# New instruction orders in the last part of an eight-core attention, experts and linear-attention kernel, and two rotations moved to VectorE

**Profile.** The page is one execution under the profiler, slowest core; times in us unless marked ns, Lnnn a source line. Parts: engine busy times, 40 slices in busy tenths (PEclk is TensorE's granted clock), DMA queues, the critical chain, the costliest instruction groups (busy, mean ns, idle before and its releaser), DMA issues. The chain is left out here.

```text
span 579.4 us, 10814 instructions; the slowest of 8 cores (574.4 to 579.4 us)
## 1 busy us (share of the span) xinstructions
PE 504.2 (87%) x4272; PEld 291.3 (50%) x4272; DVE 430.4 (74%) x631; ACT 303.8 (52%) x460; POOL 351.4 (61%) x247
## 2 busy tenths in 40 slices
PE   2699999788988999699999999999766899999875
PEld 1588777333434444234344244443425577876653
DVE  5775495798899788768778885866179889988545
ACT  2264231675776767467767567589562333332211
POOL 3140374399799999997489591987230246666620
PEclk9998899898999999989999899999997999999878
DMA  7927903801500815101808500000121820100001
GB/s 202 289 79 229 259 1 127 178 6 31 154 1 2 205 32 111 74 1 49 189 2 220 182 1 2 1 2 1 49 61 35 252 78 19 37 2 1 0 0 37
DMA packets 30168, 46.38 MB, mean 80 GB/s; under 512 B 5059, under 2 KB 17347, under 8 KB 30118
## 3 DMA queue, kind: packets, MB, share of 16 engines
q1 hardware_dynamic: 28822, 43.46, 27.6%
q10 hardware_dynamic: 1296, 2.23, 1.1%
HBM read 33.61 MB, written 12.06 MB: 79 GB/s over the span
## 5 line engine op out<-in xcount | busy, mean ns | idle before, releaser
L692 DVE TENSOR_REDUCE nm<-score 128x2 f32<-128x1024 f32 (+3 forms) x140 | 151.1, 1110 | 35.6 <-PE score L676 24.1
L1312 ACT ACTIVATE plain<-score 128x1024 f32<-128x1024 f32 (+1 forms) x112 | 97.5, 903 | 32.5 <-PE score L1104 16.9
L1366 POOL TENSOR_TENSOR base<-base,plain 128x2048 f32<-128x2048 f32 x22 | 99.6, 4527 | 16.0 <-PE acc L1122 10.0
L1104 PE MATMUL score<-q,k 48*128 48x512 bf16 (+7 forms) x768 | 90.0, 332 | 8.2 <-DVE nm L692 3.2
L1164 DVE TENSOR_TENSOR base<-base,plain 128x1536 f32<-128x1536 f32 (+1 forms) x30 | 64.6, 2155 | 11.4 <-ACT plain L1312 5.9
L1312 ACT ACTIVATE base<-score 128x1024 f32<-128x1024 f32 x48 | 48.7, 1027 | 18.5 <-PE score L664 12.1
L676 PE MATMUL score<-k,q 48*128 48x512 bf16 (+3 forms) x336 | 49.8, 337 | 7.7 <-DVE nm L692 3.7
L1122 PE MATMUL acc<-plain,vg 128*32 128x512 f32 (+3 forms) x576 | 51.2, 464 | 3.2 <-ACT plain L1312 3.2
L1104 PEld LDWEIGHTS score<-q,k 48*128 48x128 bf16 (+1 forms) x768 | 27.0, 95 | 48.6 <-DVE nm L692 17.7
L1468 POOL TENSOR_TENSOR m_rstd<-m_rstd,m_half 128x1 f32<-128x1 f32 x10 | 6.4, 636 | 49.6 <-DVE m_rstd L1464 49.6
L676 PEld LDWEIGHTS score<-k,q 48*128 48x128 bf16 x336 | 14.3, 95 | 40.3 <-DVE nm L692 15.4
(11 more groups left out here) (301 smaller groups left out, 1205.0 us busy)
## 6 DMA issues: line engine op xcount, KB each, us to landing
q<-piece_scratch SPq DMA_DIRECT2D x32, 192.0 KB, 4.2
k<-piece_scratch SPq DMA_DIRECT2D x32, 192.0 KB, 5.6
piece_scratch<-n_pieces SPq DMA_DIRECT2D x12, 256.0 KB, 3.5
piece_scratch<-raws SPq DMA_DIRECT2D x6, 512.0 KB, 4.0
raws<-in_W_in SPq DMA_DIRECT2D x4, 768.0 KB, 10.3
q<-in_query SPq DMA_DIRECT2D x8, 256.0 KB, 5.1
v_scratch<-ys ACTq DMA_DIRECT2D x8, 256.0 KB, 3.9
vg<-v_scratch SPq DMA_DIRECT2D x4, 512.0 KB, 7.2
```

The costliest lines, as they stand in the source:

```text
L692: return vec.tensor_reduce(out, src, AX.X, ALU.max, negate=True)
L1104: mm = nc.tensor.matmul(banks[odd][:, y], plane(key, fine)[rows_of[odd], first // 2, j * P:(j + 1) * P], plane(q, fine)[rows_of[odd], firs ...
L1312: nc.scalar.activation(tile_of(n, v)[:, heads[0]:heads[-1] + 1, t0:HALF].rearrange("p (a b) t -> p b a t", b=2), score[k % RING][:, :, 0:e ...
L1366: nc.gpsimd.tensor_tensor(total, total, tile_of(n, v)[:, :, t0:HALF], ALU.add)\
```

**Timings so far.**

| | before |
|---|---|
| time, median of 3 runs | 579.4 us (579.31 to 609.77) |
| time of the profiled execution | 581.22 us |
| its span, slowest core (574.4 to 579.4 over the cores) | 579.4 us |
| PE, busy in the span | 504.2 us (87%) |
| DVE, busy | 430.4 us (74%) |
| ACT, busy | 303.8 us (52%) |
| POOL, busy | 351.4 us (61%) |
| window 470 to 500 us, PE / DVE busy | 29.74 / 27.93 us |
| window 540 to 560 us, PE / DVE busy | 14.99 / 8.02 us |
| granted clock of TensorE, 490 to 500, 540 to 550, 550 to 560 us | 1.00, 0.83, 0.74 |

**Task.**

```python
def _L0_ffn_ref(x, router_w, down_w, up_w):
    logits = jnp.einsum('bth,eh->bte', x, router_w)
    weights = jax.nn.softmax(logits, axis=-1)
    top_w, top_idx = jax.lax.top_k(weights, K)          # K = 2 of 8 experts
    topk_mask = jnp.sum(jax.nn.one_hot(top_idx, E, dtype=x.dtype), axis=-2)
    gate = weights * topk_mask
    h = jnp.einsum('bth,eih->beti', x, down_w)          # 16 inner units each
    expert_out = jnp.einsum('beti,ehi->beth', _silu(h), up_w)
    return jnp.einsum('beth,bte->bth', expert_out, gate)

def _L0_attn_b_ref(X, ln_w, ln_b, W_in, b_in, W_out, b_out):
    h = _layernorm(X, ln_w, ln_b)
    Q, K, V = jnp.split(h @ W_in + b_in, 3, axis=-1)
    Q = _rope_half(Q)                                   # rotates the left half of the columns
    K = _rope_half(K)
    A = jnp.sum(_cos_sim(K) * V, axis=-2)               # one row per sequence
    return (A[:, None, :] * Q) @ W_out + b_out + X

x = x + attn_a(layernorm(x))          # x is (2, 1024, 512), float32
x = x + ffn(layernorm(x))
x = x + attn_b(layernorm(x))
return x + ffn(layernorm(x))
```

**Change tried.**

`PREP` and `ORDER` get new orders. `ORDER` now has seven lists for each engine: steps 0 to 2, 3 to 7, one each for 8, 9, 10 and 11, and one for 12 and later. In the preparation the weight parts `hw6` and `hw8` go from GpSimd to ScalarE, `lw0` goes from the preparation to step 0 on VectorE, `lw3` from step 0 into the preparation, `lw10` from step 1 to step 2. The rotation of the last key tile (`krotl`, step 10) and of the second own query tile (`qrotl`, step 10) are on VectorE, with a scratch area in `summed[:, 1]`; the others stay on GpSimd. `OUT_AT` is written with numbers and has the same values.

```diff
--- before.py
+++ after.py
@@ -1424,7 +1424,7 @@
 OWN_AT = NT + 4
 OWN_H_AT, OWN_PROJECT_AT, OWN_Q_AT = (NT - 2, NT + 2), (NT, NT + 2), (NT + 1, NT + 3)
 
-OUT_AT = {NT: (0,), NT + 1: (1, 2), NT + 2: (3,)}
+OUT_AT = {8: (0,), 9: (1, 2), 10: (3,)}
 
 
 class Experts:
@@ -1569,14 +1569,53 @@
         return [slice(0, E)] if t < TT - 1 else [slice(0, E // 2), slice(E // 2, E)]
 
 
-PREP = {'pe': "turn low00 low10 low01 low11 square0 bias0 bias1 bias2 bias3 square1", 'dve': "lw0 wol0 lw9 lw7 wol1 lw1 lnbb lw11 fix0 lw2 wol2 wol3 lw5 fix1 newton0 newton1 rest newton2 newton3 addb", 'act': "onb onat woh0 woh1 hw9 hw3 hw7 hw2 woh2 hw0 hw1 woh3 filt0 filt1 root0 hw10 root1 round table", 'pool': "hw5 hw11 hw8 hw4 start hw6"}
-LOW_AT = {0: (6, 8, 3), 1: (4, 10), 2: ()}
-ORDER = {'pe': ("k out h2 turnx down0 outt gat down oproj up v", "out turnx oh h2 gat outt down0 down up k oq oproj v", "turnx oh oprod h2 turnl downl gat down up k oproj v cols oq"), 'dve': ("rest addx lw sum top stats norm tri norm2 gate keep", "addx htl ohtl top rest kv sum stats kadd gate norm norm2 qadd vadd keep", "aql htl addx top gatel sum stats ohtl kadd norm gate norm2 kv keep qadd vadd acol lowout"), 'act': ("round n1t gat uph exps grown", "n1t hth gat ohth round exps sq grown", "n1t hth ohth n1tl expsl gat wout exps sq qt grown aqh"), 'pool': ("rstd rr", "rstd summed rr krot keep", "rstd keep rr krot summed qrot")}
+PREP = {
+    'pe': "turn low00 low01 low10 low11 square0 bias0 square1 bias1 bias2 bias3",
+    'dve': "wol0 lw9 lw7 wol1 lw1 lnbb lw11 lw3 fix0 lw2 wol2 wol3 lw5 fix1 newton0 newton1 rest newton2 newton3 addb",
+    'act': "onb onat woh0 woh1 hw9 hw7 hw3 hw0 hw1 hw2 woh2 filt0 filt1 hw8 woh3 root0 root1 round hw10 table hw6",
+    'pool': "hw11 hw5 hw4 start"}
+LOW_AT = {0: (0, 6, 8), 1: (4,), 2: (10,)}
+ORDER = {
+    'pe': (
+        "h2 k out turnx v down0 outt gat down oproj up",
+        "turnx out outt down0 oh h2 gat oq down up k oproj v",
+        "turnx oh h2 gat down up k oproj v",
+        "turnx h2 gat up k down v oq",
+        "turnx oh gat down up h2 k oproj v",
+        "oq turnx gat cols down up",
+        "oprod turnl downl gat down up turnx"),
+    'dve': (
+        "rest addx lw sum top stats norm norm2 tri gate keep",
+        "addx top ohtl htl sum rest kv stats gate norm kadd norm2 vadd qadd keep",
+        "htl kv addx ohtl sum top stats kadd gate norm2 qadd keep norm vadd lowout",
+        "htl top sum stats kadd addx gate norm2 norm kv keep vadd lowout",
+        "htl addx top stats ohtl norm gate kadd norm2 sum kv krotl keep qadd qrotl vadd lowout",
+        "addx top gate keep norm sum stats kv norm2 lowout acol",
+        "aql addx top gatel sum norm gate lowout"),
+    'act': (
+        "round n1t gat uph exps grown",
+        "n1t hth gat ohth round exps sq grown",
+        "n1t hth ohth gat wout exps sq grown",
+        "gat n1t hth wout sq qt exps grown",
+        "n1t wout hth ohth exps grown sq gat",
+        "sq n1t qt gat wout grown exps aqh",
+        "n1t n1tl gat expsl wout exps"),
+    'pool': (
+        "rstd rr",
+        "summed rstd rr krot keep",
+        "keep rstd rr krot summed qrot",
+        "keep rr summed krot rstd",
+        "rstd keep rr krot summed qrot",
+        "rr rstd krot summed keep",
+        "rstd")}
+
+
+STEPS_FROM = (3, NT, NT + 1, NT + 2, NT + 3, NT + 4)
 
 
 def step_order(engine, s):
 
-    return ORDER[engine][0 if s < 3 else 1 if s < NT else 2].split()
+    return ORDER[engine][sum(s >= first for first in STEPS_FROM)].split()
 
 
 def numbered(order):
@@ -1667,6 +1706,16 @@
         def wide(t):
             return b0 if t == TT - 1 else bw
         block = ctx.enter_context(nc.Block())
+
+        def rotate(eng, ops, swap, i, x, table, n, chain):
+
+            ch = Chain(eng, chain, n, 3)
+            left = x[:, i, 0:NROPE]
+            pairs = left.rearrange("p (n two) -> p n two", two=2)[:, :, ::-1]
+            swp = swap.rearrange("p (n two) -> p n two", two=2)
+            ch.link(ops.tensor_tensor(swp, pairs, table[:, 1].rearrange("p (n two) -> p n two", two=2), ALU.mult))
+            ch.link(ops.tensor_tensor(left, left, table[:, 0], ALU.mult))
+            ch.link(ops.tensor_tensor(left, left, swap, ALU.add))
 
         @block.sync
         def _(sp):
@@ -2108,6 +2157,16 @@
                             dve.wait_ge(s_vb, s - 3)
                             vec.scalar_tensor_tensor(v[:, i], k[:, i], rinv[:, i], v[:, i], ALU.mult, ALU.mult)\
                                 .then_inc(s_kv, 1)
+                    elif name == "krotl":
+                        if t == NT - 1:
+                            dve.wait_ge(s_kv, NT - 2)
+                            dve.wait_ge(s_ss, NT)
+                            rotate(dve, vec, summed[:, 1, 0:NROPE], t % 2, k, rope[:, t], t, s_rk)
+                    elif name == "qrotl":
+                        if s == OWN_PROJECT_AT[1]:
+                            dve.wait_ge(s_rope, 16 * (NROPED + 1))
+                            dve.wait_ge(s_qb, 2)
+                            rotate(dve, vec, summed[:, 1, NROPE:2 * NROPE], 1, q, own_rope[:, 1], 1, s_rq)
                     elif name == "acol":
                         if s == NT + 3:
                             dve.wait_ge(s_col, 1)
@@ -2252,16 +2311,6 @@
         @block.gpsimd
         def _(pool):
             g = nc.gpsimd
-            def rotate(i, x, table, n, chain):
-
-                ch = Chain(pool, chain, n, 3)
-                left = x[:, i, 0:NROPE]
-                pairs = left.rearrange("p (n two) -> p n two", two=2)[:, :, ::-1]
-                swp = sw[:].rearrange("p (n two) -> p n two", two=2)
-                ch.link(g.tensor_tensor(swp, pairs, table[:, 1].rearrange("p (n two) -> p n two", two=2), ALU.mult))
-                ch.link(g.tensor_tensor(left, left, table[:, 0], ALU.mult))
-                ch.link(g.tensor_tensor(left, left, sw[:], ALU.add))
-
             def keep_res(t):
 
                 i = t // PER_OWN
@@ -2297,7 +2346,8 @@
                             if t >= 2:
                                 pool.wait_ge(s_kv, t - 1)
                             g.tensor_tensor(rinv[:, t % 2], ss[:, t % 2], ex.half[:, 0:1], ALU.pow).then_inc(s_rinv, 1)
-                            rotate(t % 2, k, rope[:, t], t, s_rk)
+                            if t < NT - 1:
+                                rotate(pool, g, sw[:], t % 2, k, rope[:, t], t, s_rk)
                     elif name == "summed":
                         u = s - 4
                         if 0 <= u < NT - 1:
@@ -2308,11 +2358,10 @@
                                 pool.wait_ge(s_summed, u)
                                 g.tensor_tensor(summed[:, 0], summed[:, 0], v[:, u % 2], ALU.add).then_inc(s_summed, 1)
                     elif name == "qrot":
-                        if s in OWN_PROJECT_AT:
-                            i = OWN_PROJECT_AT.index(s)
+                        if s == OWN_PROJECT_AT[0]:
                             pool.wait_ge(s_rope, 16 * (NROPED + 1))
-                            pool.wait_ge(s_qb, i + 1)
-                            rotate(i, q, own_rope[:, i], i, s_rq)
+                            pool.wait_ge(s_qb, 1)
+                            rotate(pool, g, sw[:], 0, q, own_rope[:, 0], 0, s_rq)
                     elif name == "keep":
                         if 0 <= t < NT:
                             if t == 0:
```

**Estimate beforehand.** VectorE's order was taken to bind the preparation, a nearly full TensorE from step 3, a serial chain the end. Gains 3.5 + 0.7 + 1.0 + 1.8 = 7.0 us, less 1 us, leave 6 us: 573.4 us, within 569.5 to 578 us.

**Effect.** The edit hardly moved the run time (-0.38%).

The changed kernel takes 577.3 us (median of 20 runs) against 579.52 us for the kernel before (median of 20). The ratio is 0.9962, with a 95% interval of 0.9949 to 0.9975: faster by 0.4%, clear of noise, and a little over a third of what was forecast. Runs whose cores were disturbed are left out of every ratio.

What follows compares the result with a forecast made beforehand.

Steps and rivals of the forecast that it cites:

- The preparation wins 3.5 us: Preparation: VectorE starts with `wol0`, does four words while ScalarE works, and `square1` no longer waits behind bias products; about 3.5 us won.
- Norm ahead of the key's sum (`kadd`): Steps 7 and 8: `norm` comes ahead of `kadd` in step 7, so TensorE's turn waits less in step 8; about 0.7 us.
- Step 8 wins 1.0 us: Step 8: the 1.23 us `kv` leaves the stretch ahead of `hTl`, for which TensorE waited 0.68 us; about 1 us won.
- The later weight part `lw10` and the router's maximum (`top`) ahead of the low part of h: Steps 2 to 7: `lw10` delays table and tile releases about 1.5 us, `top` precedes `htl`; 1 us taken off for both.
- The end wins 1.8 us: Step 11: query's turn and copy move ahead of the columns, `kv` falls from 1.22 to about 0.74 us; 1.8 us won.
- The way to be slower: Steps 3 to 7: `htl` behind `top`, `rstd` behind `summed` each cost 1.5 us a step, step 3 stalls; 582 us, chance 0.03.

**Why the prediction was right and wrong.**

The forecast was 573.4 us, a gain of 6 us; the time was 577.3 us, a gain of 2.2 us. Direction and range held, the size was off by nearly three times. The main cause of the small gain is the new order of steps 3 to 7: it cost 1.1 of the 1.4 us that steps 0 to 7 lost and withheld another 0.9 us in steps 8 and 9, against 2.8 us won by the preparation and 1.5 us by the end (medians over the cores). With the lists of steps 3 to 7 alone put back, steps 0 to 7 took 1.1 us less, tiles 5 to 7 took 0.9 us less, and the kernel took 575.28 us, ratio 0.9926 (0.9906 to 0.9945) against the changed kernel's 0.9962 (0.9949 to 0.9975).

- *The preparation wins 3.5 us, since VectorE no longer waits for ScalarE's part.* The mechanism was right, the term was too large: the stretch from the opening transposes to the first output product fell from 20.8 to 17.9 us, and to 17.7 us with the preparation changed alone (577.58 us, ratio 0.9957). What was missed is the next limit, and there are two. On the six cores whose granted clock was lower in this stretch the filter products on TensorE decide, with 17.8 to 19.3 us. On the two at the upper level it is ScalarE, which still makes six weight parts, 3.68 us, before it copies the filter's output; these cores took 17.4 us. Before, every core needed 20.8 to 20.9 us. As the time is that of the slowest core, the median's 2.8 us can overstate what this stretch gave: the slowest core of the changed kernel's profile won 1.6 us here.
- *Norm ahead of the key's sum (`kadd`) shortens the turn's wait by 0.7 us.* This failed. The waits of 0.35 and 0.40 us at the start of step 8 went, but the key's sum, now behind the router's gate as well as the norm, came 4.5 us after its product began instead of 3.4, and its rotation on GpSimd came later with it.
- *Step 8 wins 1.0 us, since the weighted value (`kv`) leaves the stretch ahead of the low part of h.* This failed in the changed kernel: tiles 5 to 7 took 21.9 us as before. The idea was right on its own: with the old lists of steps 3 to 7 they took 20.9 us, also where the preparation was the old one. With the late rotation `kv` began 0.89 us late, and GpSimd's running sum then lay beside the weight part (`lowout`) ahead of the awaited low part, which took 1.67 us instead of 0.88. That it is the place of the key's sum, and not another word of those lists, rests on the trace, where GpSimd stood idle for 2.24 us waiting for that key's square. Moving the low part of h alone, or TensorE's output product alone, left the 21.9 us as they were; the key's sum was not moved by itself.
- *The later weight part `lw10` and the router's maximum (`top`) ahead of the low part of h together cost 1 us.* The mechanism was seen and put too low; I treated it as a discount on the gains, though it put a wait of 0.20 to 0.69 us into each of steps 4 to 7, where the kernel before had none. Moving the low part of h back in front won 1.2 us in steps 0 to 7. `lw10` in step 1 again won 0.1 to 0.5 us there on like cores, 0.6 us by the median. With the 0.7 us that were credited to `norm`, the forecast for this stretch was a loss of about 0.3 us, and it lost 1.4 us.
- *The end wins 1.8 us.* It won 1.5 us (6.0 to 4.5 us from the last value product to the scaled query), by the mechanism named. What now bounds it is `lowout`, which still stands between the value's sum and `kv`, and the column products.
- *The way to be slower, 1.5 us lost in each of five steps, 582 us.* It named three reasons. The low part of h (`htl`) behind the router's maximum was real and cost 1.2 us in all, not 1.5 us a step. `rstd` behind `summed` on GpSimd cost nothing that shows in steps 0 to 7: with it kept and the low part moved back they took 80.1 us, with all the old lists of steps 3 to 7 80.2 us. The stall in step 3 came, TensorE waited 2.60 us there for the norm of a tile, but with the output product put ahead of that turn, which removed the wait, steps 0 to 7 still took 81.0 us.

The step that failed is thus the sum over steps 3 to 8: 0.7 + 1.0 us won and 1.0 us lost were forecast, a gain of 0.7 us, and the runs showed a loss of 1.4 us in steps 0 to 7 and nothing won in step 8. It counted the waits that the new places of words remove, in the rows of the kernel before, and did not place each moved word between the event that it waits for and the one that waits for it. For `htl` that needed no run: from 470 to 500 us VectorE was busy for 27.93 of 30 us and TensorE for 29.74 of 30 us before the change, so a word put ahead of `htl` was likely to show on TensorE.

**What to carry to other kernels.**

When two engines are both nearly full, put ahead of everything the word for which the other one stands, and judge a new order by walking each moved word to what it releases, through the third engine too: here the trace has the sum of a key, 1 us later on VectorE, followed by a stall of TensorE a step later by way of GpSimd. A change that bundles reorderings of several stages should be taken apart by stage, since a loss in one hides behind the gains of the others: the same change without its middle wins 0.7% instead of 0.4%. And once a wait is removed, look for the next limit, on more than one core: here it was TensorE on some and ScalarE on others, by the granted clock.

**What the runs showed of the hardware.**

VectorE operations with two operands in SBUF stretched beside GpSimd, while those that read one operand from PSUM did not. The same `kv` took 0.75 us with GpSimd idle and 1.85 us in the changed kernel's step 8, where it began with a GpSimd operation of 1.31 us and ended at 523.07 us, 0.55 us after it. With the old lists of steps 3 to 7 it began 0.40 us before a GpSimd operation of 1.73 us was over, took 0.95 us, and again ended 0.55 us after it. `lowout` with its 1.67 us ended 0.56 us after GpSimd's running sum. So in these three cases the VectorE operation is as long as the rest of the GpSimd operation and about 0.55 us more. `kadd` and `vadd`, which read PSUM, stayed at 0.67 to 0.70 us. The third link of the key's rotation on VectorE took 1.40 us beside GpSimd's running sum, and the query's third link 0.42 us without it.

The Trainium skill, "SBUF — State Buffer", section "SBUF: two separate sides", says that a VectorE operation with two SBUF inputs and a GpSimd operation that reads SBUF exclude each other for a whole instruction, whichever starts first. The traces agree, with the 1.85, 1.67, 1.40 and 0.95 us; the last shows that an overlap costs little when the GpSimd operation is nearly over.

The cores of one profiled execution do not share a granted clock in a stretch. After the same idle time of about 3.1 us some cores had a clock of 1.00 in the 4 us from the opening transposes on (three cores before, two after), and the others 0.59 to 0.64 in the kernel before and 0.50 to 0.64 in the changed one; which cores they were differed.
